# Attention of a two-layer graph network: four experts' scores from explicit queries and keys in 32-row strips of TensorE, instead of products through u

## Chip, cores and metric

The kernel runs on one core of one Trainium2 chip. The metric is the device time of one execution in microseconds; the time before is the median of three runs.

## What is computed

The input holds 128 graphs of 128 tokens with 256 features. Four stages follow one another: a graph block, a mixture of feed-forward experts, a second graph block, and an attention block. Only the last one is touched by the change. In the reference it is

```python
xn = (x - mean) / jnp.sqrt(var + EPS) * norm_w
gate = jax.nn.softmax(xn @ router_w.T + router_b, axis=-1)
xc = xn.reshape(B, T, C, DC)                        # C = 4 chunks of DC = 64 features
qkv = jnp.einsum('btcd,ekd->btcek', xc, qkv_w)      # E = 4 experts, H = 2 heads, DH = 32
attn = jnp.einsum('bcehtd,bcehsd->bcehts', q, k) * scale
attn = jax.nn.softmax(attn, axis=-1)
y = jnp.einsum('bcehts,bcehsd->bcehtd', attn, v)
y = jnp.einsum('btced,eod->btceo', y, proj_w) + proj_b
out = jnp.einsum('btceo,bte->btco', y, gate).reshape(B, T, D)
return residual + out @ out_w.T
```

So every graph has 32 attention matrices of 128x128: 8 pairs of chunk and head, times 4 experts.

## The kernel before

`attention` works on groups of NU = 4 graphs (W = 512 tokens), G = 32 groups. `attention_order` writes out one list of uses for a group; every engine walks that same list, and `turns` runs it with parts of the neighbouring groups mixed in (a use marked -1 belongs to the group before, +1 to the one after). The list has 32 steps, one for each graph b and pair q. `turns` puts two groups in the body of a loop, the rest before and behind it. What a step has:

- **u** (L2037, L2039): the query and key weights are multiplied once, at the start, to one 64x64 matrix for each expert and head. It is kept in a high and a low part (Ah, Al), in a rounded 32-bit format (F32R). A u use makes, for one expert and 512 tokens, two products of 512 columns; ACT copies the result's high part to uh (L1912), DVE subtracts to get the low part ul (L1850).
- **score** (L2053, L2055): two products of 512 columns (4 experts x 128 queries) with 128 rows of features, high and low parts in the rows. The negated row maxima come in as one row of ul, which a DMA (L1627) writes there. ACT takes the exponential (L1918).
- **nat** (L2008): the same scores in the other orientation, from up (L1990) and xz, for the row maxima alone; DVE reduces them (L1838).
- **value** (L2066, L2071): 4 products into four 32-column strips of TensorE for the sums of the exponentials (sums), 4 more for the weighted values (av). These and all products on xT are plain 32-bit products.
- shared work of a group: transposes (rows, L1979), router (L1996), v (L2014), the reciprocal of the sums (L1829), spread (L2079, L1857), projection (proj, L2087) and the final product (fin, L2096, L2098, added by DVE on L1863).

The six one-bank PSUM tiles `banks` go round over all uses that need one (`Turn.BANKS`), so a use waits for whoever read its bank six uses before:

```python
    for use in order:
        if use[1] in READER or use[1] in ("score", "nat"):
            bank[use] = len(bank) % BANKS
```

## Time and profile before

| what | value |
|---|---|
| median of 3 runs | 5994.66 us (5988.18 to 5998.2) |
| span of the profiled execution | 5980.0 us |
| graph block, experts, second graph block | 0 to 2980.8 us (first constant of attention is fetched at 2980.81) |
| first and last score product (L2053) | 3054.4 and 5945.6 us |
| busy over the span | PE 92%, PEld 68%, DVE 59%, ACT 45%, POOL 22% |

The profiled execution's own time is its span; it lies 14.7 us below the median of the runs. PE is TensorE's matrix product, PEld its loading of the stationary operand, DVE VectorE, ACT ScalarE, POOL GpSimd. A 32-bit product (128x128 by 128xN) stands in the trace as two matmul rows and two load rows, an F32R product as one of each. A row that says "x8" merges eight instructions in a row; its time runs from the first one's start to the last one's end.

### The profile page before, as it was taken

The page shows a single profiled execution, that of the slowest core. Times are in us where ns is not written, and L with a number is a line of the kernel's source. Part 1 is how long each engine was busy: PE and PEld are TensorE (multiplying, and loading weights), DVE is VectorE, ACT ScalarE, POOL GpSimd, SP SyncE. Part 2 cuts the span into 40 slices and gives each one's busy share as a digit, 9 for nine tenths or more (in the row PEclk, how much of TensorE's full clock was granted, in tenths as well). Part 3 has the DMA queues.
Part 4 walks back from the last instruction along what each step waited for, and adds up shares of the span by engine and source line. Part 5 has one row for each costly group of instructions (what it writes and reads, how often), then busy time and mean ns, then how long its engine had stood idle before and what let it go on. Part 6 is the DMA issues. An engine that isn't in the chain of part 4 may idle for free. (4 is left out here: it accounts for less than half of the span.)

```text
span 5980.0 us, 111066 instructions
## 1 busy us (share of the span) xinstructions
PE 5510.4 (92%) x37508; PEld 4060.5 (68%) x37508; DVE 3554.7 (59%) x7276; ACT 2714.5 (45%) x4787; POOL 1297.8 (22%) x1479
## 2 busy tenths in 40 slices
PE   6777778999999699999989999999999999999998
PEld 5666666888888488888756666666666666666665
DVE  4555652222222488878667666776676676666765
ACT  1111111111111255555456666666666666666665
POOL 2333331111111233344211111111111111111110
PEclk8878888999999799999989999999999999999999
DMA  3433322212121122122100000000000000000000
GB/s 70 73 62 64 71 64 77 60 57 58 61 51 36 62 67 61 61 61 62 51 12 13 13 15 11 17 13 13 17 13 13 17 13 13 13 13 17 13 13 12
DMA packets 209208, 224.63 MB, mean 38 GB/s; under 512 B 27792, under 2 KB 191632, under 8 KB 208720
## 3 DMA queue, kind: packets, MB, share of 16 engines
q1 hardware_dynamic: 190816, 180.57, 11.2%
q0 software_dynamic: 17920, 37.84, 2.5%
q8 instruction: 287, 4.70, 0.3%
q14 instruction: 185, 1.52, 0.1%
HBM read 128.10 MB, written 88.29 MB: 36 GB/s over the span
## 5 line engine op out<-in xcount | busy, mean ns | idle before, releaser
L1850 DVE TENSOR_TENSOR d_ul<-d_bank,d_uh 64x512 fp32r<-64x512 f32 x1024 | 697.4, 685 | 681.2 <-ACT d_uh L1912 669.9
L1912 ACT ACTIVATE d_uh<-d_bank 128x512 fp32r<-128x512 f32 x1024 | 611.4, 597 | 353.3 <-PE d_bank L2039 342.2
L1838 DVE TENSOR_REDUCE d_mx<-d_bank 128x4 f32<-128x512 f32 x1024 | 686.8, 684 | 129.3 <-PE d_bank L2008 113.3
L1918 ACT ACTIVATE d_pt<-d_bank 128x512 f32<-128x512 f32 x1024 | 613.0, 599 | 306.8 <-PE d_bank L2055 282.7
L2053 PE MATMUL d_bank<-d_uh,d_xs 128*128 128x512 f32 x1024 | 500.9, 489 | 95.1 <-issue 67.3
L855 PE MATMUL b_yp<-b_w,b_mid 128*128 128x256 f32 x2560 | 562.1, 380 | 2.0 <-issue 1.4
L855 PEld LDWEIGHTS b_yp<-b_w,b_mid 128*128 128x128 f32 x2560 | 483.3, 190 | 74.5 <-issue 10.6
L766 ACT ACTIVATE b_mid<-b_mp,b_b 128x512 f32<-128x512 f32 x160 | 110.2, 689 | 808.6 <-PE b_mp L129 808.6
L1287 PE MATMUL c_yp<-c_w,c_hid 128*128 128x256 f32 x2048 | 465.0, 380 | 0.9 <-DVE c_x L1187 0.9
L2037 PE MATMUL d_bank<-d_xs,d_Ah 128*128 128x512 f32 x1024 | 463.2, 452 | 0.0
L2008 PE MATMUL d_bank<-d_up,d_xz 128*128 128x512 f32 x1024 | 444.5, 435 | 4.3 <-DVE d_mx L1838 3.1
L2066 PE MATMUL d_sums<-d_pt,d_ones 128*32 128x128 f32 x8192 | 435.4, 284 | 4.6 <-PE d_bank L1979 1.2
L1287 PEld LDWEIGHTS c_yp<-c_w,c_hid 128*128 128x128 f32 x2048 | 384.3, 190 | 65.1 <-issue 16.1
L2066 PEld LDWEIGHTS d_sums<-d_pt,d_ones 128*32 128x32 f32 x8192 | 164.9, 108 | 375.5 <-issue 328.5
L2071 PE MATMUL d_av<-d_pt,d_v 128*32 128x128 f32 x8192 | 412.1, 273 | 0.0
L2055 PE MATMUL d_bank<-d_ul,d_xo 128*128 128x512 f32 x1024 | 407.9, 398 | 0.0
L2039 PE MATMUL d_bank<-d_xs,d_Al 128*128 128x512 f32 x1024 | 407.8, 398 | 0.0
L1697 POOL CAST d_xo<-d_xz 64x512 fp32r<-64x512 f32 x128 | 78.1, 610 | 1494.2 <-PE d_bank L2055 998.1
L1892 ACT ACTIVATE d_up<-d_bank 128x512 fp32r<-128x512 f32 x512 | 301.5, 597 | 133.9 <-PE d_bank L1990 133.9
L2053 PEld LDWEIGHTS d_bank<-d_uh,d_xs 128*128 128x128 f32 x1024 | 196.2, 192 | 242.2 <-issue 150.5
L730 POOL DMA_INDIRECT b_xg<-x1n_rows,b_ids x160 | 152.5, 953 | 853.3 <-DMA b_ids<-token_of_slot 814.5
L815 DVE TENSOR_TENSOR b_y<-b_yp,b_b 128x512 f32<-128x512 f32 x80 | 55.4, 692 | 441.3 <-PE b_yp L855 441.3
(222 smaller groups left out, 11055.7 us busy)
## 6 DMA issues: line engine op xcount, KB each, us to landing
expert_rows<-b_y SPq DMA_DIRECT2D x40, 512.0 KB, 2.7
a_x<-in_x SPq DMA_DIRECT2D x32, 512.0 KB, 7.8
x_rows<-a_x SPq DMA_DIRECT2D x32, 512.0 KB, 6.6
x1n_rows<-a_x1n SPq DMA_DIRECT2D x32, 512.0 KB, 8.2
b_w<-in_ew SPq DMA_DIRECT2D x16, 1024.0 KB, 5.6
c_x<-x_rows SPq DMA_DIRECT2D x32, 512.0 KB, 3.9
x_rows<-c_x SPq DMA_DIRECT2D x32, 512.0 KB, 2.9
d_x<-x_rows SPq DMA_DIRECT2D x32, 512.0 KB, 4.0
```

Source lines behind the costliest of these rows:

```text
L855: last = nc.tensor.matmul(yp[g.u][t // 2][:, t % 2, :], mid[g.u][:, f, t * P:(t + 1) * P], w2[e.u][:, f, :], start=(f == 0), stop=(f == FT ...
L1287: last = nc.tensor.matmul(yp[t // 2][:, t % 2, :], hid[g.u][:, f, t * P:(t + 1) * P], w2[:, f, :], start=(f == 0), stop=(f == FT - 1))
L1838: nc.vector.tensor_reduce(mx[:, q, b, :], bank_of(use)[:, :].rearrange("p (e s) -> p e s", e=E1), AX.X, ALU.max, negate=True).then_inc(mx_ ...
L1850: ins = nc.vector.tensor_tensor(ul[q % 2][r, :, e, :], bank[r, :].rearrange("p (b t) -> p b t", b=NU), uh[q % 2][r, :, e, :].bitcast(F32), ...
L1912: nc.scalar.activation(uh[q % 2][:, :, e, :], bank[:, :].rearrange("p (b t) -> p b t", b=NU), ACT.Copy).then_inc(uh_ok.sem, 1)
L1918: nc.scalar.activation(pt[k % 4][:, :, :].rearrange("p e t -> p (e t)"), bank_of(use)[:, :], ACT.Exp, scale=SCALE).then_inc(e_ok.sem, 1)
L2008: nc.tensor.matmul(bank[:, :], xz[:, q // NH, b * P:(b + 1) * P], up[k // 8 % 2][:, b, :, :].rearrange("p e s -> p (e s)"), start=True, st ...
L2037: nc.tensor.matmul(bank[:, :], Ah[:, h * E1 + e, :, :].rearrange("p k i -> p (k i)"), xs[g.u][:, c, :], start=True, stop=False)
L2053: nc.tensor.matmul(bank[:, :], xs[g.u][:, c, b * P:(b + 1) * P], uh[q % 2][:, b, :, :].rearrange("p e s -> p (e s)"), start=True, stop=False)
L2055: nc.tensor.matmul(bank[:, :], xo[:, c, b * P:(b + 1) * P], ul[q % 2][:, b, :, :].rearrange("p e s -> p (e s)"), start=False, stop=True)\
L2066: nc.tensor.matmul(sums[R * e:R * (e + 1), b * P:(b + 1) * P], ones[:, q, :], pt[k % 4][:, e, :], start=(k == 0), stop=(k == NS - 1))
L2071: last = nc.tensor.matmul(av[R * e:R * (e + 1), b * P:(b + 1) * P], v[:, b, c // 2, c % 2, e, h, :], pt[k % 4][:, e, :], start=True, stop= ...
```

## The change

The u products, their high and low parts, up, xz, xo and the DMA of the maxima go. In their place:

- **qk**: queries and keys of a pair of chunks are made explicitly in 32 bits, 8 uses in a group, each with two products of 512 columns that use 64 rows of TensorE each and write both banks of the tile `bank`. ACT copies them to qT or kT, 1024 columns in one instruction (one of the eight is DVE's).
- **score** is now one use for a pair of chunk and head and all four graphs (8 in a group, called rounds below): for every graph and every expert a product of 32 rows (strip e of the array, bank e of the four-bank tile S) that adds the maximum (`sel`, F32R), and one of 32 rows from kT and qT (32 bits). ACT takes the exponential in two instructions of 1024 columns.
- **nat** is one use for the same, 16 products of 32 rows into the same S, three rounds ahead of the score. DVE reduces it in two instructions of 1024 columns. Before a score can write S, both reductions of the nat before must be done; before a nat can, both exponentials of the score.
- **turned**: the maxima of two pairs are transposed through PE and copied by DVE (4 in a group).
- All other uses share the two banks of `bank`, each waiting for the reader of the one before. spread, v, rows and proj handle twice as much at a time, fin two graphs. The projection's copy moves from ACT to DVE.
- The list is rewritten (`jobs`); two more groups stand outside the loop.

```diff
@@ -1325,57 +1325,64 @@
+    jobs = [
+        [(0, "qk", 2, "k"), (0, "v", 1, 0)],
+        [(0, "turned", 1), (0, "qk", 3, "q"), (0, "v", 1, 1)],
+        [(0, "qk", 3, "k"), (0, "gates"), (1, "rows")],
+        [(-1, "spread", 0), (1, "qk", 0, "q"), (0, "turned", 2), (1, "router")],
+        [(-1, "spread", 1), (1, "qk", 0, "k"), (-1, "spread", 2)],
+        [(-1, "spread", 3), (1, "qk", 1, "q"), (0, "turned", 3)],
+        [(-1, "proj"), (1, "qk", 1, "k"), (1, "v", 0, 0)],
+        [(-1, "fin", 0), (1, "qk", 2, "q"), (1, "turned", 0), (-1, "fin", 1), (1, "v", 0, 1)],
+    ]
...
+    for i in range(CH):
+        group, k = (0, i - 1) if i else (-1, CH - 1)
+        ahead = (0, "nat", i + 3) if i + 3 < CH else (1, "nat", i + 3 - CH)
+        order.append((0, "score", i))
+        order += after_score[i]
+        order.append(jobs[i][0])
+        order += after_first[i]
+        order.append((group, "value", k, 0))
+        early = Turn.reader(jobs[i][0]) == "dve"
+        if early:
+            order += [jobs[i][1], ahead, (group, "value", k, 1)]
+        else:
+            order += [(group, "value", k, 1), ahead, jobs[i][1]]
+        if i == 0:
+            order.append((-1, "sums"))
+        order += jobs[i][2:]
...
-    BANKS = 6
-    order = attention_order()
...
+    def reader(use):
+        return "dve" if use[1:] == ("qk", 3, "k") else Turn.READER[use[1]]
...
+        if what in ("score", "nat"):
+            return ("S",)
+        if what in ("rows", "qk", "v", "spread", "proj"):
+            return (0, 1)
...
-        xTr = sb("xTr", [P, CP, W], F32R)
-        xs = [sb(f"xs{u}", [P, C1, W], F32R) for u in range(2)]
-        xz = sb("xz", [P, C1, W], F32R)
-        xo = sb("xo", [P, C1, W], F32R)
-        up = [sb(f"up{j}", [P, NU, E1, P], F32R) for j in range(2)]
-        uh = [sb(f"uh{h}", [P, NU, E1, P], F32R) for h in range(2)]
-        ul = [sb(f"ul{h}", [P, NU, E1, P], F32R) for h in range(2)]
-        v = sb("v", [P, NU, CP, 2, E1, NH, DH])
-        mx = sb("mx", [P, CH, NU, E1])
-        mxT = [sb(f"mxT{u}", [P, P], F32R) for u in range(2)]
+        qkT = [sb(f"{k}T", [P, CH, W]) for k in "qk"]
+        mx = [sb(f"mx{k}", [P, E1, R]) for k in range(2)]
+        mxT = [sb(f"mxT{k}", [P, P], F32R) for k in range(2)]
...
-        pt = [sb(f"pt{k}", [P, E1, P]) for k in range(4)]
+        pt = [sb(f"pt{k}", [P, E1, W]) for k in range(2)]
...
-        banks = [pb(f"bank{k}", [P, W]) for k in range(Turn.BANKS)]
+        S = pb("S", [P, E1, W])
+        bank = pb("bank", [P, 2, W])
...
+                        i = use[2]
+                        r, m = i % 2, mx[i // 2 % 2]
+                        dve.wait_ge(nat_ok.sem, nat_ok.at(g, i + 1))
+                        if r == 0 and not (isinstance(g.n, int) and g.n == 0 and i < CH // 2):
+
+                            p = i // 2
+                            dve.wait_ge(wrote_bank, t.value((use[0], "turned", p - 2) if p >= 2
+                                                            else (use[0] - 1, "turned", p + 2), "pe"))
+                        for k in range(2):
+                            nc.vector.tensor_reduce(m[:, 2 * k:2 * k + 2, NU * r:NU * r + NU],
+                                                    S[:, 2 * k:2 * k + 2, :].rearrange("p e (b s) -> p e b s", b=NU),
+                                                    AX.X, ALU.max, negate=True).then_inc(mx_ok.sem, 1)
...
+                        i = use[2]
+                        act.wait_ge(s_ok.sem, s_ok.at(g, i + 1))
+                        act.wait_ge(a_ok.sem, a_ok.at(g, 2 * (i - 1)))
+                        for k in range(2):
+                            nc.scalar.activation(pt[i % 2][:, 2 * k:2 * k + 2, :], S[:, 2 * k:2 * k + 2, :], ACT.Exp,
+                                                 scale=SCALE).then_inc(e_ok.sem, 1)
...
+                    if other[1] == "score":
+                        pe.wait_ge(e_ok.sem, e_ok.at(g, 2 * (other[2] + 1)))
+                    elif other[1] == "nat":
+                        pe.wait_ge(mx_ok.sem, mx_ok.at(g, 2 * (other[2] + 1)))
...
+                    elif what == "qk":
+                        _, _, p, kind = use
+                        free(t, use, (use[0], "rows"))
+                        for r in range(2):
+                            last = nc.tensor.matmul(bank[:, r, :], wT[half_of(r), KIND[kind], p % NH, :],
+                                                    xT[half_of(r), p // NH, :], start=True, stop=True)
+                        wrote(last)
...
                     elif what == "nat":
-
+                        i = use[2]
+                        free(t, use, (use[0], "qk", i // 2, "q"), (use[0], "qk", i // 2, "k"))
+                        for b in range(NU):
+                            for e in range(E1):
+                                last = nc.tensor.matmul(S[:, e, tokens(b)], qkT[0][rows_of(e), i, tokens(b)],
+                                                        qkT[1][rows_of(e), i, tokens(b)], start=True, stop=True)
+                        last.then_inc(nat_ok.sem, 1)
...
+                    elif what == "turned":
+                        p = use[2]
+                        free(t, use)
+                        pe.wait_ge(mx_ok.sem, mx_ok.at(g, 4 * p + 4))
+                        wrote(nc.tensor.transpose(bank[:, 1, 0:P], mx[p % 2][:, :, :].rearrange("p e r -> p (e r)"),
+                                                  ident[:, :]))
+                    elif what == "score":
+
+                        i = use[2]
+                        free(t, use, (use[0], "turned", i // 2))
+                        m = mxT[i // 2 % 2]
+                        for b in range(NU):
+                            for e in range(E1):
+                                nc.tensor.matmul(S[:, e, tokens(b)], sel[rows_of(e), NU * (i % 2) + b, :],
+                                                 m[rows_of(e), :], start=True, stop=False)
+                            for e in range(E1):
+                                last = nc.tensor.matmul(S[:, e, tokens(b)], qkT[1][rows_of(e), i, tokens(b)],
+                                                        qkT[0][rows_of(e), i, tokens(b)], start=False, stop=True)
+                        last.then_inc(s_ok.sem, 1)
...
+                        two = slice(2 * bp * P, 2 * (bp + 1) * P)
+                        for e in range(E1):
+                            nc.tensor.matmul(sums[rows_of(e), two], ones[:, i, :], pt[i % 2][:, e, two],
+                                             start=((i, bp) == (0, 0)), stop=((i, bp) == (CH - 1, 1)))
...
-                    elif what == "u":
-
-                        q, e = use[2] // E1, use[2] % E1
-                        c, h = q // NH, q % NH
-                        if use[2] == 0:
-                            pe.wait_ge(xs_low.sem, xs_low.done(g))
-                            pe.wait_ge(xs_high.sem, xs_high.done(g))
-                        bank = bank_for(t, use)
-                        nc.tensor.matmul(bank[:, :], Ah[:, h * E1 + e, :, :].rearrange("p k i -> p (k i)"),
-                                         xs[g.u][:, c, :], start=True, stop=False)
-                        wrote(t, nc.tensor.matmul(bank[:, :], Al[:, h * E1 + e, :, :].rearrange("p k i -> p (k i)"),
-                                                  xs[g.u][:, c, :], start=False, stop=True), use)
-                    elif what == "score":
-
-
-                        b, q = k % NU, k // NU
-                        c = q // NH
-                        if b == 0:
-                            was_read(pe, t, *[(0, "u", E1 * q + e) for e in range(E1)])
-                            pe.wait_ge(row_in[q % 2], 16 * (NU * g.n + q // 2 + 1))
-                            if q % NH == 0:
-                                pe.wait_ge(xo_ok.sem, xo_ok.at(g, c + 1))
-                        bank = bank_for(t, use)
-                        nc.tensor.matmul(bank[:, :], xs[g.u][:, c, b * P:(b + 1) * P],
-                                         uh[q % 2][:, b, :, :].rearrange("p e s -> p (e s)"), start=True, stop=False)
-                        nc.tensor.matmul(bank[:, :], xo[:, c, b * P:(b + 1) * P],
-                                         ul[q % 2][:, b, :, :].rearrange("p e s -> p (e s)"), start=False, stop=True)\
-                          .then_inc(s_ok.sem, 1)
```

How the list falls on the engines, at two places.

PE, one steady step of before, just behind the loop's start (uh and ul are u's parts, xs and xo the features, pt the exponentials):

```order
L2037 MATMUL d_bank<-d_xs,d_Ah 128x512
L2039 MATMUL d_bank<-d_xs,d_Al 128x512
L1960 REGISTER_ALU
L2053 MATMUL d_bank<-d_uh,d_xs 128x512
L2055 MATMUL d_bank<-d_ul,d_xo 128x512
L2066 MATMUL d_sums<-d_pt,d_ones 32x128 x4
L2071 MATMUL d_av<-d_pt,d_v 32x128 x4
```

PE, the middle of a round of after (the score of round 4 stands ahead of it; the first row is a spread), with what each waits for:

```order
L2045 MATMUL d_bank<-d_rech,d_spread 128x512 [waits d_dve_read_bank]
L2045 MATMUL d_bank<-d_rech,d_spread 128x512
L2021 MATMUL d_sums<-d_pt,d_ones 32x256 [waits d_e_ok]
L2021 MATMUL d_sums<-d_pt,d_ones 32x256 x3
L2024 REGISTER_ALU
L2029 MATMUL d_av<-d_pt,d_v 32x128 [waits d_y_ok]
L2029 MATMUL d_av<-d_pt,d_v 32x128 x7
L1610 REGISTER_ALU [waits d_act_read_bank]
L1967 MATMUL d_bank<-d_xT,d_wT 128x512 [waits d_dve_read_bank]
L1967 MATMUL d_bank<-d_xT,d_wT 128x512
L1991 MATMUL d_S<-d_kT,d_qT 128x128 [waits d_dve_read_bank,d_act_read_bank,d_e_ok]
L1991 MATMUL d_S<-d_kT,d_qT 128x128 x15
```

What was one score of one graph beside one u is now a nat of four graphs, held by the exponentials (d_e_ok), with the next use of `bank` and half of a value use ahead of it.

DVE before, from the loop's start, around the statistics of the next group:

```order
L1850 TENSOR_TENSOR d_ul<-d_bank,d_uh 64x4x128
L1829 RECIPROCAL d_rec<-d_rec 128x128
L74 ISA
L1739 BN_STATS d_stats<-d_x 128x6 x4
L1741 ISA
L1742 ISA
L1745 BN_AGGR d_mv<-d_stats 128x2 x4
```

DVE of after, rounds 6 and 7 (d_oT is the projection's copy, d_mx the maxima, d_mxT their transpose, d_res the final sum):

```order
L1825 CAST d_mxT<-d_bank 128x128
L1835 COPY d_oT<-d_bank 128x1024
L1729 BN_STATS d_stats<-d_x 128x6 x4
L1735 BN_AGGR d_mv<-d_stats 128x2 x4
L1818 TENSOR_REDUCE d_mx<-d_S 128x2x4 x2
L1842 TENSOR_TENSOR d_res<-d_bank,d_res 128x512
L1818 TENSOR_REDUCE d_mx<-d_S 128x2x4 x2
L1825 CAST d_mxT<-d_bank 128x128
L1842 TENSOR_TENSOR d_res<-d_bank,d_res 128x512
```

The maxima of round 6 now stand behind the projection's copy and the statistics; the transpose's copy and the second final sum of round 7 stand behind the maxima of that round.

## Rows read from the trace of the kernel before

**Rows 1.** windows view, attention: us, busy (x) by engine, granted clock
```profile
3041.00:5960.00 2919.00, 2808.86 (x25019) 1804.37 (x25017) 2018.40 (x3561) 1846.46 (x3370) 464.02 (x652) 0.98 0.04 14
```

**Rows 2.** line L2053: ns min/median/max, first and last start us
```profile
L2053 PE MATMUL d_bank<-d_uh,d_xs x1024: 387/397/1416, 3054.4 to 5945.6; 128*128 128x512 f32 x171
```

**Rows 3.** timeline of PE, one step: start, us, engine, line, form, count
```profile
4067.52 0.60 PE L1979 MATMUL d_bank<-d_ident,d_xn 128*128 128x128 f32 x4
4068.05 0.43 PE L2066 MATMUL d_sums<-d_pt,d_ones 128*32 128x128 f32 x8
4068.29 0.40 PE L2071 MATMUL d_av<-d_pt,d_v 128*32 128x128 f32 x8
4068.62 0.50 PE L2079 MATMUL d_bank<-d_rech,d_spread 128*128 128x512 f32 x1
4068.95 0.40 PE L2037 MATMUL d_bank<-d_xs,d_Ah 128*128 128x512 f32 x1
4069.19 0.39 PE L2039 MATMUL d_bank<-d_xs,d_Al 128*128 128x512 f32 x1
```

**Rows 4.** timeline of PEld, the same step
```profile
4068.04 0.16 PEld L2066 LDWEIGHTS d_sums<-d_pt,d_ones 128*32 128x32 f32 x8 [0.17 <-issue]
4068.18 0.24 PEld L2071 LDWEIGHTS d_av<-d_pt,d_v 128*32 128x32 f32 x8
4068.62 0.19 PEld L2079 LDWEIGHTS d_bank<-d_rech,d_spread 128*128 128x128 f32 x1 [0.20 <-issue]
4068.73 0.19 PEld L2037 LDWEIGHTS d_bank<-d_xs,d_Ah 128*128 128x128 f32 x1
```

**Rows 5.** timeline of PE, the loop's jump back, twice
```profile
3864.61 0.79 PE L2053 MATMUL d_bank<-d_uh,d_xs 128*128 128x512 f32 x1 [4.64 <-issue]
...
4048.32 0.79 PE L2053 MATMUL d_bank<-d_uh,d_xs 128*128 128x512 f32 x1 [4.72 <-issue]
```

**Rows 6.** windows view, behind that jump
```profile
4047.50:4054.30 6.80, 5.98 (x11) 3.81 (x12) 2.80 (x6) 3.23 (x6) 0.00 (x0) 0.50 0.02 5
```

**Rows 7.** timeline of PE, the router (L1996)
```profile
4077.25 1.84 PE L1996 MATMUL d_bank<-d_rw,d_xT 128*128 128x4 f32 x16
```

**Rows 8.** line L1946, set-up, 32-row loads: ns min/median/max
```profile
L1946 PEld LDWEIGHTS d_bank<-d_y x16: 281/328/329, 2989.0 to 2995.1; 32*128 32x128 f32 x16
```

**Rows 9.** timeline, last products of the run, one engine after another
```profile
5969.24 0.59 PE L2098 MATMUL d_bank<-d_pbo,d_gateT 128*128 128x256 f32 x2
5969.87 0.43 DVE L1863 TENSOR_TENSOR d_res<-d_bank,d_res 128x256 f32<-128x256 f32 x1 [6.93 <-PE d_bank L2098]
5970.35 0.30 PEld L2096 LDWEIGHTS d_bank<-d_owT,d_oT 128*128 128x128 f32 x2 [0.92 <-DVE d_res L1863]
```

**Rows 10.** lines by form, 3100 to 5900 us: count, busy us, mean ns, idle
```profile
L1838 DVE TENSOR_REDUCE d_mx<-d_bank 128x4 f32<-128x512 f32 x979 | 657.5, 684 | 126.4 <-PE d_bank L2008 110.6 <-DVE d_res L1863 7.1
L1918 ACT ACTIVATE d_pt<-d_bank 128x512 f32<-128x512 f32 x983 | 588.5, 599 | 293.9 <-PE d_bank L2055 270.3
...
L1829 DVE RECIPROCAL d_rec<-d_rec 128x128 f32<-128x128 f32 x124 | 115.5, 932 | 0.0
...
L1759 DVE SCALAR_TENSOR_TENSOR d_xn<-d_xn,d_rs,d_nw 128x256 f32<-128x256 f32 x120 | 62.3, 577 | 1.0
...
L1863 DVE TENSOR_TENSOR d_res<-d_bank,d_res 128x256 f32<-128x256 f32 x120 | 48.6, 405 | 0.0
...
L1739 DVE BATCH_NORM_STATS2 d_stats<-d_x 128x6 f32<-128x256 f32 x120 | 40.0, 390 | 0.0
...
L1842 DVE CAST d_mxT<-d_bank 128x128 fp32r<-128x128 f32 x31 | 8.4, 272 | 0.0
...
L1896 ACT ACTIVATE d_ex<-d_lg 128x16 f32<-128x16 f32 x30 | 6.2, 208 | 0.0
```

**Rows 11.** timeline of PE, final products and half a projection
```profile
4003.25 1.02 PE L2096 MATMUL d_bank<-d_owT,d_oT 128*128 128x256 f32 x4
...
4079.83 1.94 PE L2087 MATMUL d_bank<-d_y,d_wp 128*64 128x512 f32 x8
```

More of the change, by code:

```diff
@@ new lines, in pair_of, with place_of @@
+def pair_of(i):
+    p = i // 2
+    return p // NH, p % NH, i % 2
+def place_of(c, h):
+    return 2 * (NH * (c // 2) + h) + c % 2
+def attention_order():
+    jobs = [
[3 rows of a table added]
+        [(-1, "spread", 0), (1, "qk", 0, "q"), (0, "turned", 2), (1, "router")],
[4 rows of a table added]
+    ]
+    after_score = [
+        [(1, "normalise"), (1, "normalise again")],
+        [],
+        [(-1, "high part")],
+        [],
+        [(2, "load")],
+        [],
+        [],
+        [],
+    ]
+    after_first = [
+        [],
+        [(-1, "inverse", b) for b in range(NU)] + [(-1, "gate sums")],
+        [(-1, "low part"), (0, "residual"), (1, "scale")],
+        [],
+        [(1, "exp gates")],
+        [],
+        [(2, "statistics")],
+        [],
+    ]
+    order = []
+    for i in range(CH):
[14 more added lines that the diff above has]
+        order += jobs[i][2:]
@@ L1379, in attention_order @@
     return order
 class Turn:
-    READER = {"rows": "act", "up": "act", "v": "act", "gates": "act", "proj": "act",
-              "router": "dve", "max": "dve", "u": "dve", "spread": "dve", "fin": "dve"}
-    BANKS = 6
-    order = attention_order()
-    bank = {}
-    for use in order:
-        if use[1] in READER or use[1] in ("score", "nat"):
-            bank[use] = len(bank) % BANKS
-    WHOLE = (-1, 0, 1)
+    READER = {"rows": "act", "qk": "act", "v": "act", "gates": "act",
+              "router": "dve", "turned": "dve", "spread": "dve", "proj": "dve", "fin": "dve"}
@@ new lines, with banks @@
+    WHOLE = (-1, 0, 1, 2)
+    @staticmethod
+    def reader(use):
+        return "dve" if use[1:] == ("qk", 3, "k") else Turn.READER[use[1]]
+    @staticmethod
+    def banks(use):
+        what = use[1]
+        if what in ("score", "nat"):
+            return ("S",)
+        if what in ("rows", "qk", "v", "spread", "proj"):
+            return (0, 1)
+        if what in ("router", "gates"):
+            return (0,)
+        if what == "turned":
+            return (1,)
+        if what == "fin":
+            return (use[2],)
+        return ()
@@ L1402, in __init__ @@
             if use[1] in Turn.READER:
-                reader = Turn.READER[use[1]]
+                reader = Turn.reader(use)
                 n["pe"] += 1
@@ L1865, in body @@
+                        read(t, nc.vector.tensor_tensor(rows, bank[:, k, :].rearrange("p (b d) -> p b d", b=2), rows,
+                                                        ALU.add), use)
+                        if k == 1:
                             was_read(dve, t, use)
```

564 lines of the change are left out of this document (214 added, 350 removed).

## Prediction

> **What bounds the kernel now.** I read the windows first: from 3041 to 5960 us PE is busy for 2808.9 of 2919 us at a granted clock of 0.98, DVE for 2018.4, ACT for 1846.5 [rows 1]. Then the line of the scores: 1024 of them from 3054.4 to 5945.6 us [rows 2], so 2.826 us a step and 90.4 us for a group of 32 steps, 2894 us for all. Only this stretch can change much; the 2981 us of the other stages stay.
>
> The timeline of PE shows what fills a step [rows 3]. F32R products of 512 columns follow each other by 0.24 us. The eight rows of the sums (four 32-bit products in four column strips) take 0.24 us until the eight of av start: 30 ns for each load and matmul; at a transpose's spacing (below) eight in a row would take 0.86. Changing the shape of the array costs: four transposes, 0.107 us apart ((0.60 - 0.28) / 3, 0.28 being one's length), would be issued by 4067.95, and the sums start at 4068.05, so 0.10 us into the strips; av is issued by 4068.53, but the next load only starts at 4068.62 [rows 4], and L2037, due at 4068.53 + 0.24, starts at 4068.95: 0.2 us out of them [rows 3]. Nothing else stands between the products: this stage is PE's from end to end, except at the loop's jump back. That comes every 183.7 us, two groups; PE then stands for 4.7 us [rows 5] and the next 6.8 us run at clock 0.50, the 1.2 GHz level [rows 6]. I count a jump as 8 us: 4.7 idle and 3.4 lost.
>
> **The change: PE's work shrinks, and a chain takes its place.** Gone are, per group, 64 products of 512 for u, 32 for nat, 64 for scores and 16 for up: 176 x 0.24 = 42 us, all on the path. What comes has row strips, of which the trace shows none side by side. Bounds: as fast as column strips, 30 ns a pair of load and matmul [rows 3], or one behind another as in the router, whose 16 pairs of full width are (1.84 - 0.25) / 15, about 0.11 us apart, 0.25 being the length of one [rows 7]. A load of 32 rows is not shorter than a full one (328 ns at the low clock [rows 8]), so all the gain must come from strips side by side. I take 30 ns, since column strips are the only strips the trace has, and since by the code the four row strips load from different partitions; the other end is a rival.
>
> With that: a score use has 16 F32R products and 16 of 32 bits in two passes, 48 pairs, 1.44 us; a nat 32 pairs, 0.96. Half a value use: sums of 256 columns, as long as one final product, 0.43 us ((1.02 - 0.38) / 3 = 0.213 a row, two rows each [rows 11]), and av 0.48: 0.91. A qk or v: two half-height products side by side, 0.86 (1.71 if not). spread 0.46, rows 0.86, projection 2 x 1.7 (1.94 less tails [rows 11]), half a fin 6 x 0.43 = 2.56, router 1.84.
>
> The readers work on 1024 columns now, which no row has. DVE: (684 - 272) / 384 = 1.07 ns a column, so 684 + 549 = 1.23 us; ACT: (599 - 208) / 496 = 0.79, so 1.00 us [rows 10]. Lower ends are these; upper ends are two 512s, 1.37 and 1.20. Handing over: a product's result is readable 0.17 us after its issue, the reader starts 0.04 us on, and PE's load starts 0.05 us after the reader ends [rows 9].
>
> S is one tile for score and nat, so each round is a chain: score, exponentials, nat, maxima, next score. Without anything between it is 1.54 + 0.22 + 2.00 + 0.05 + 1.06 + 0.22 + 2.46 + 0.05 = 7.6 us. But PE has a use of `bank` and half a value or more ahead of the nat. From the score's last issue, in us:
> - Round 0: qk 1.06 with its change of shape, both value halves 1.92, then nat 1.06: 4.04; maxima 2.73. Round: 1.54 + 4.04 + 2.73 = 8.3. normalise (four instructions of 577 ns [rows 10] and four lighter ones) is done by then.
> - Round 1: DVE copies the transpose and then has four reciprocals of 932 ns [rows 10], free at 4.6; nat was issued at 3.4. The maxima start late: 8.7.
> - Round 2: gates wait for DVE's copy of the qk, nat issued at 4.1: 8.4.
> - Rounds 3, 4, 5: spread, value half, then the qk waits for DVE's spread (0.65 + 0.22 + 1.23 + 0.05 = 2.15), nat issued at 4.1, maxima done at 6.8. Round 4: 8.4. In round 3 value half, turned and router (3.3) outlast the maxima: 9.0. In round 5 the next score needs the transpose that DVE copies behind them: 8.7.
> - Round 6: the projection 3.6, its copy on DVE to 5.1, only then the qk; nat issued at 7.1: 11.4. The statistics (4 x 390 ns and less) lie in that wait.
> - Round 7: fin 2.8, value half, qk, nat issued at 5.9, maxima done at 8.6, transpose copied by 8.9, only then the second fin to 11.5, its reading by DVE, and v until 13.4: 15.0.
>
> The sum is 77.9, say 78 us a group, of which PE works some 67 with changes of shape. ACT (16 exponentials, 12 copies of 1024, 10 short ones: about 34 us) and DVE (about 42) hide in it. 32 x 78 = 2496, and 14 jumps at 8 us make 2608, against 2894: -286. The first score should come some 8 us sooner than at 3054, as three nats replace 32 ahead of it, each of the 32 bounded by DVE's 684 ns, while eight uses of `bank` replace products that had six banks; I bound this by -20 and +15. The DMAs of the maxima (256) and POOL's copies fall away, but none lay on the path. The profiled execution gives 5980 - 294 = 5686; the median of the runs lies 14.7 higher: **5700 us**. A measurement of this kernel can tell about 0.2%, 12 us, from no change.
>
> **The page on strips.** The rows above have no four row strips; by them the price is 30 ns. The Trainium skill, TensorE: Matmul & The Clock Gate, section Measured speedup vs the span model, gives 3.07x, not 4x, for four strips of 32 rows at 512 columns. An estimate from that and the router's spacing is 115 / 3.07 = 37 ns; 640 pairs a group would add 4.8 us, and the sum would be 5854 us.
>
> **Rivals.**
> - *Strips one behind another* (ends slower). If the loads of 128 columns queue, score and nat take 80 x 0.115 = 9.2 us a round instead of 2.4, 54 us more a group, and the halves of qk on the path some 6 more: 32 x 60 = 1920, 7620 us. It decides from 294 / 32 / 640, some 14 ns a pair, on: above 44 ns the change loses. For it: loads of full width stand 0.11 us apart. Against: eight column loads take 0.16 us together [rows 4]. 8%.
> - *A strip's load waits for its own product* (ends slower). A pass then costs 0.107 + 0.107 in a strip: nat 1.71, score 2.36 us, 1.67 more a round, 428 in all: 6130 us. Against: L2037's load starts at 4068.73 while L2079 still streams [rows 3, 4], full width over full width. The Trainium skill, same page, section The mechanism, has it that loads overlap products in flight only where the row group differs, which would give this; the trace disagrees for the full array, and shows nothing of strips. 5%.
> - *The clock falls once more a group.* PE now waits in every round. It fell behind a gap of 4.7 us [rows 5, 6]; my longest gap is 1.9, in round 7. One or two stretches of 6.8 us at 1.2 GHz add 3.4 to 6.8 us a group: 5810 to 5920 us. 12%.
> - *A shorter chain.* If changes of shape hide in waits, and copies overlap, 74 us a group: 5570 us. 13%.
> - *Gain eaten up*: pairs of about 44 ns, or each reader's work of 1024 columns at its upper end and more waits for `bank`: about 5990 us. 4%.
>
> **Numbers.** The forecast has 58%, its own range 5600 to 5850. The range runs from the shorter chain, less the gain at the start and some of the change of shape, to beyond the fallen clock: 5470 to 5970; it leaves out the two slow rivals and part of the last. Faster: 58 + 12 + 13 and half of the last, 85%. Same 2%. Slower: 8 + 5 %, 13%.
>
> **What would show it.** In the profile after: PE busy 80 to 88% of the stage, clock still 0.95 or more; score rows (L2007, L2010) 1.4 to 1.5 us for 48 matmuls; DVE waiting for L1991 and PE's score for DVE's maxima (L1818) in most rounds; loop turns 164 us apart (2 x 78 + 8). It is wrong in its base if the 32 nat matmuls take over 1.4 us; wrong in the chain if a group lies outside 73 to 84 us with strips as priced; wrong in the clock if its mean in the stage is below 0.93.

## The result, and the profile after

| | before | after |
|---|---|---|
| median (4 runs each, same chip) | 5996.43 us (5988.18 to 6003.37) | 5567.23 us (5564.45 to 5578.54) |
| ratio | | 0.9289 [0.9276, 0.9302] |
| span of the profiled execution | 5980.0 us | 5564.3 us |
| first score product | 3054.4 us | 3040.9 us |

Faster by 7.1%. From span to span it is 415.7 us less where the forecast's sum had 294: 122 us more, and 33 us outside the forecast's own range of 5600 to 5850, though inside the whole range of 5470 to 5970.

The windows of the stage, after (as in [rows 1]: length, then busy time and count of PE, PEld, DVE, ACT and POOL, then the granted clock, the DMA share and GB/s):

```profile
3041.00:5500.00 2459.00, 2126.41 (x36661) 1425.27 (x36660) 1193.96 (x1729) 1075.35 (x1257) 296.25 (x398) 0.98 0.05 15
...
3100.00:5400.00 2300.00, 1987.71 (x34077) 1330.63 (x34069) 1123.23 (x1637) 998.43 (x1168) 279.67 (x377) 0.98 0.05 15
```

PE is busy for 86% of the first stretch, against 96% in [rows 1]; DVE for 49% against 69, ACT for 44% against 63. So no engine is full: that points to a chain that sets the time. The groups of instructions by form, from 3100 to 5400 us, say where the chain runs (idle time, and what ended it, stands last):

```profile
L1818 DVE TENSOR_REDUCE d_mx<-d_S 128x8 f32<-128x1024 f32 x468 | 549.4, 1216 | 461.7 <-PE d_S L1991 461.7
L1889 ACT ACTIVATE d_pt<-d_S 128x1024 f32<-128x1024 f32 x466 | 451.8, 1021 | 456.2 <-PE d_S L2010 456.2
...
L2007 PE MATMUL d_S<-d_mxT,d_sel 32*128 32x128 f32 x3740 | 302.9, 313 | 196.9 <-DVE d_mx L1818 109.4 <-issue 46.5 <-DVE d_mxT L1825 41.0
...
L1967 PE MATMUL d_bank<-d_xT,d_wT 64*128 64x512 f32 x932 | 274.7, 667 | 38.7 <-DVE d_y L1831 29.3 <-DVE d_oT L1835 9.4
L1991 PE MATMUL d_S<-d_kT,d_qT 32*128 32x128 f32 x7456 | 273.4, 283 | 0.0
...
L2063 PE MATMUL d_bank<-d_owT,d_oT 128*128 128x256 f32 x464 | 125.1, 392 | 40.9 <-DVE d_mxT L1825 40.9
...
L1798 DVE RECIPROCAL d_rec<-d_rec 128x128 f32<-128x128 f32 x116 | 98.0, 907 | 0.0
```

DVE's idle time ahead of the maxima ends with nothing but the nat, ACT's ahead of the exponentials with nothing but the score. 197 of PE's 312 idle us in this stretch (2300 - 1987.71) stand before the score's first product (L2007): 109.4 end with the maxima, 41.0 with the copy of their transpose, and the 46.5 that end with nothing in the profile are the loop's jumps. That is the loop of the score's S, ACT, the nat's S and DVE. The readers' lengths were priced at 1.23 and 1.00 us; they are 1.22 and 1.02.

Round 1 of a steady group on PE, with the score of round 1 first and that of round 2 last (start, us, engine, line, form, count, and in brackets the idle time ahead and what ended it):

```profile
4219.26 0.33 PE L2007 MATMUL d_S<-d_mxT,d_sel 32*128 32x128 f32 x4 [1.41 <-DVE d_mx L1818]
4219.43 0.44 PE L2010 MATMUL d_S<-d_qT,d_kT 32*128 32x128 f32 x8
4219.62 0.31 PE L2007 MATMUL d_S<-d_mxT,d_sel 32*128 32x128 f32 x4
...
4220.80 0.33 PE L1998 MATMUL d_bank<-d_ident,d_mx 128*128 128x128 f32 x1
4221.06 0.64 PE L2021 MATMUL d_sums<-d_pt,d_ones 128*32 128x256 f32 x8
4221.52 0.62 PE L2029 MATMUL d_av<-d_pt,d_v 128*32 128x128 f32 x16
4222.07 1.13 PE L1967 MATMUL d_bank<-d_xT,d_wT 64*128 64x512 f32 x4
4223.13 1.17 PE L1991 MATMUL d_S<-d_kT,d_qT 32*128 32x128 f32 x32
4224.23 0.64 PE L2021 MATMUL d_sums<-d_pt,d_ones 128*32 128x256 f32 x8
...
4227.01 0.33 PE L2007 MATMUL d_S<-d_mxT,d_sel 32*128 32x128 f32 x4 [0.64 <-DVE d_mx L1818]
```

And DVE in the same round:

```profile
4221.17 0.29 DVE L1825 CAST d_mxT<-d_bank 128x128 fp32r<-128x128 f32 x1 [1.96 <-PE d_bank L1998]
4221.38 3.38 DVE L1798 RECIPROCAL d_rec<-d_rec 128x128 f32<-128x128 f32 x4
4224.67 2.29 DVE L1818 TENSOR_REDUCE d_mx<-d_S 128x8 f32<-128x1024 f32 x2
```

How to read it: the four products of 32 rows that add the maxima and the four 32-bit ones (two passes, x8) of one graph take 0.36 us to the next graph's, 12 pairs, about 30 ns each, in the rest of the score 0.33. (A pair, or pass, is one load row and one matmul row.) From the score's start to the next use is 1.54 us, from the nat's start to the next 1.10. The nat was issued by 4224.23, but DVE had its four reciprocals until 4224.7, and only then the maxima: the next score starts 0.05 us behind them.

Starts of the rounds of two neighbouring groups, as measured on the rows of L2007, against the sum's rounds:

| round | 0 | 1 | 2 | 3 | 4 | 5 | 6 | 7 | group |
|---|---|---|---|---|---|---|---|---|---|
| forecast, us | 8.3 | 8.7 | 8.4 | 9.0 | 8.4 | 8.7 | 11.4 | 15.0 | 77.9 |
| group from 4287.3 (a jump at its end) | 8.13 | 7.75 | 8.30 | 8.72 | 8.29 | 8.49 | 11.23 | 19.43 | 80.3 |
| group from 4209.5 (a jump ahead of it) | 9.75 | 7.75 | 8.31 | 8.80 | 8.40 | 8.57 | 11.24 | 14.94 | 77.8 |

Rounds 0 to 6 of the one and round 7 of the other make a group without a jump: 75.85 us.

### The profile page after: what moved, and what is told of

The parts are those of the page before. It is cut to its first block and busy times, and to the rows that moved or that the text cites. A ratio compares the mean times of both kernels' runs of the same rounds, so it can differ in the third digit from the quotient of the medians.

```text
span 5564.3 us, 121964 instructions
## 1 busy us (share of the span) xinstructions
PE 4849.6 (87%) x49748; PEld 3694.4 (66%) x49748; DVE 2729.0 (49%) x5445; ACT 1951.2 (35%) x2675; POOL 1123.4 (20%) x1220
## 5 line engine op out<-in xcount | busy, mean ns | idle before, releaser
L1818 DVE TENSOR_REDUCE d_mx<-d_S 128x8 f32<-128x1024 f32 x512 | 601.1, 1216 | 514.4 <-PE d_S L1991 514.3
L1889 ACT ACTIVATE d_pt<-d_S 128x1024 f32<-128x1024 f32 x512 | 496.4, 1021 | 497.9 <-PE d_S L2010 497.9
L2007 PE MATMUL d_S<-d_mxT,d_sel 32*128 32x128 f32 x4096 | 331.8, 313 | 212.6 <-DVE d_mx L1818 120.2
L2007 PEld LDWEIGHTS d_S<-d_mxT,d_sel 32*128 32x128 f32 x4096 | 207.5, 191 | 290.7 <-DVE d_mx L1818 186.2
L2010 PE MATMUL d_S<-d_qT,d_kT 32*128 32x128 f32 x8192 | 386.8, 304 | 0.0
L1991 PEld LDWEIGHTS d_S<-d_kT,d_qT 32*128 32x128 f32 x8192 | 252.4, 186 | 161.9 <-issue 128.1
L1967 PE MATMUL d_bank<-d_xT,d_wT 64*128 64x512 f32 x1024 | 304.0, 671 | 43.7 <-DVE d_y L1831 30.1
L2021 PE MATMUL d_sums<-d_pt,d_ones 128*32 128x256 f32 x4096 | 331.2, 395 | 0.0
L2010 PEld LDWEIGHTS d_S<-d_qT,d_kT 32*128 32x128 f32 x8192 | 329.2, 194 | 0.0
L1991 PE MATMUL d_S<-d_kT,d_qT 32*128 32x128 f32 x8192 | 301.3, 283 | 2.8 <-ACT d_pt L1889 1.8
L563 PE MATMUL a_yp<-a_w,a_mid 128*128 128x256 f32 x1024 | 272.4, 424 | 0.8 <-ACT a_mid L512 0.8
```

What stands on the lines that cost most here:

```text
L563: last = nc.tensor.matmul(yp[t // 2][:, t % 2, :], mid[g.u][:, f, t * P:(t + 1) * P], w2[:, f, :], start=(f == 0), stop=(f == H0 // P - 1))
L1818: nc.vector.tensor_reduce(m[:, 2 * k:2 * k + 2, NU * r:NU * r + NU], S[:, 2 * k:2 * k + 2, :].rearrange("p e (b s) -> p e b s", b=NU), AX. ...
L1889: nc.scalar.activation(pt[i % 2][:, 2 * k:2 * k + 2, :], S[:, 2 * k:2 * k + 2, :], ACT.Exp, scale=SCALE).then_inc(e_ok.sem, 1)
L1967: last = nc.tensor.matmul(bank[:, r, :], wT[half_of(r), KIND[kind], p % NH, :], xT[half_of(r), p // NH, :], start=True, stop=True)
L1991: last = nc.tensor.matmul(S[:, e, tokens(b)], qkT[0][rows_of(e), i, tokens(b)], qkT[1][rows_of(e), i, tokens(b)], start=True, stop=True)
L2007: nc.tensor.matmul(S[:, e, tokens(b)], sel[rows_of(e), NU * (i % 2) + b, :], m[rows_of(e), :], start=True, stop=False)
```

## Experiments

The ratios are each to runs of the kernel before on the same chip, so that they compare with 0.9289; 1% of it is 60 us.

**no_max_added.** The 16 products of a score that add the maximum go.

```diff
-                            for e in range(E1):
-                                nc.tensor.matmul(S[:, e, tokens(b)], sel[rows_of(e), NU * (i % 2) + b, :],
-                                                 m[rows_of(e), :], start=True, stop=False)
```

> Leaves out the 16 selection products of each score (L2007), so that the row maximum is not subtracted before the exponential; the transposes of the maxima stay. Theory A (score lies on the chain of every round, and its price is the number of load and matmul pairs times 28 ns): a graph's part of a score falls from 0.334 to about 0.23 us, 0.43 us a round, 8 x 32 x 0.43 = 110 us less than the changed kernel, 5457 us. Theory B (the maxima on DVE are what ends each round, so PE's own work counts little): under 30 us less.

Measured 5433.75 us, ratio 0.9082 [0.9065, 0.9099]: 2.1 points or 124 us under the change (theory A had 110). Every round fell, by 0.36 to 0.45 us (round 0 from 8.13 to 7.77, round 7 from 14.94 to 14.51), and the score still waits for the maxima. 16 x 28 ns is 0.45 us. So PE's score lies whole on the path although PE is not full, as the chain has it.

**nat_expert_by_expert.** The same 16 products of a nat in another order: all four graphs of an expert, then the next expert.

```diff
-                        for b in range(NU):
-                            for e in range(E1):
+                        for e in range(E1):
+                            for b in range(NU):
```

> The 16 products of a nat are issued expert by expert (four graphs in the same strip in a row) instead of graph by graph (four strips in turn); same products, same result. Theory A (products start in the order of issue, so strips overlap only if neighbours in the queue use different ones): a nat takes 32 passes of 0.107 us, 3.4 instead of 1.0 us; nat is on the chain of every round, 2.4 x 8 x 32 = 610 us more, about 6180 us. Theory B (the queue sorts them out by itself): within 20 us of the changed kernel.

Measured 6036.41 us, ratio 1.0086 [1.006, 1.0112]: the order alone gives the whole gain back, and more, about 480 us. The nat's row, with the same 32 passes as at 4223.13 above:

```profile
4305.37 2.82 PE L1991 MATMUL d_S<-d_kT,d_qT 32*128 32x128 f32 x32
4308.11 0.64 PE L2021 MATMUL d_sums<-d_pt,d_ones 128*32 128x256 f32 x8
```

2.74 us instead of 1.10 to the next use: (2.82 - 0.28) / 31 = 82 ns a pass instead of 29. 256 x 1.64 is 420 us, and the clock of the stage fell from 0.98 to 0.95; no run separates what the rest is made of. The expectation of 610 took all strips' overlap for lost; some is left where one expert follows another. So here the strips' side-by-side work depends on neighbours in the program lying in different strips.

**nat_one_strip.** All 16 products of a nat read the rows of expert 0, so all stand in one strip.

```diff
-                                last = nc.tensor.matmul(S[:, e, tokens(b)], qkT[0][rows_of(e), i, tokens(b)],
-                                                        qkT[1][rows_of(e), i, tokens(b)], start=True, stop=True)
+                                last = nc.tensor.matmul(S[:, e, tokens(b)], qkT[0][rows_of(0), i, tokens(b)],
+                                                        qkT[1][rows_of(0), i, tokens(b)], start=True, stop=True)
```

> All four experts' nat products read the rows of expert 0, so all use strip 0 of the array (the maxima of experts 1 to 3 are then those of expert 0); the order of issue, the count of instructions and the four PSUM banks are as in the changed kernel. Theory A (the gain of the strips is side-by-side work in different strips): nat 3.4 us instead of 1.0, as in the run with the order changed, about 6180 us. Theory B (a product of 32 rows is cheap by itself, whichever strip it uses): within 20 us of the changed kernel. If a strip's load also waits for its own product, 32 x 0.214 = 6.8 us a nat, 7050 us.

Measured 6594.11 us, ratio 1.1037 [1.1008, 1.1066]: some 1050 us more, between the two expectations, so the total decides nothing and the rows must. PE's timeline and the windows:

```profile
4396.39 4.68 PE L1991 MATMUL d_S<-d_kT,d_qT 32*128 32x128 f32 x32
4401.00 1.08 PE L2021 MATMUL d_sums<-d_pt,d_ones 128*32 128x256 f32 x8
...
4410.74 3.83 PE L1991 MATMUL d_S<-d_kT,d_qT 32*128 32x128 f32 x32
4414.51 0.64 PE L2021 MATMUL d_sums<-d_pt,d_ones 128*32 128x256 f32 x8
```

```profile
3100.00:6300.00 3200.00, 2966.74 (x33673) 2189.30 (x33671) 1111.61 (x1609) 986.94 (x1156) 270.14 (x376) 0.85 0.04 11
4395.00:4405.00 10.00, 10.00 (x84) 7.31 (x82) 3.62 (x4) 1.62 (x2) 0.00 (x0) 0.67 0.01 2
```

At full clock a pass takes (3.83 - 0.28) / 31 = 0.115 us, the spacing of full-width pairs in the router [rows 7]: a strip's next load does not wait for the strip's own product, which would make it 0.21. The rival's price is refuted. 256 x 2.67 = 683 us is this. The other 370 go with the clock, whose mean in the stage fell from 0.98 to 0.85: between the levels of 1.2 and 2.4 GHz that is three tenths of the time at the lower one, and the rows there look like 4401.00, where a half value's sums take 1.08 instead of 0.64 us. The fall of the clock was in neither theory. That it makes up all of the 370 is an inference; no run holds the clock and changes the strips.

**qk_one_half.** Both products of a qk read the same 64 rows, so they cannot stand side by side. The queries and keys of every second chunk are then wrong; the work is the same in number and size.

```diff
-                            last = nc.tensor.matmul(bank[:, r, :], wT[half_of(r), KIND[kind], p % NH, :],
-                                                    xT[half_of(r), p // NH, :], start=True, stop=True)
+                            last = nc.tensor.matmul(bank[:, r, :], wT[half_of(0), KIND[kind], p % NH, :],
+                                                    xT[half_of(0), p // NH, :], start=True, stop=True)
```

> Both products of a qk use read the upper 64 rows, so they use the same half of the array (queries and keys of every second chunk are then those of the first). Theory A (the two halves run side by side): a qk takes 1.71 instead of 0.86 us; seven of eight stand ahead of a nat on the chain, of which round 0 and rounds 1 to 7 take all of it: 0.86 x 8 x 32 = 220 us more at most, 190 with some of it in waits: 5760 to 5790 us. Theory B (no overlap of halves today): no difference.

Measured 5812.51 us, ratio 0.9728 [0.970, 0.9756]: 263 us more. The qk's four passes take 1.98 us instead of 1.13. 8 x 0.85 x 32 is 218 us. Most of the rest stands at the jumps: the two rounds around one are 6.1 to 9.8 us longer, 7.9 in the mean of 13, where the change has 5.7, and the stage's clock is 0.96 instead of 0.98. The expectation, 190 to 220 us, left that out. So halves of 64 rows run side by side too, and each qk is on the path, as the rounds had it.

**half_max.** Each reduction of a nat reads 512 of its 1024 columns.

```diff
-                            nc.vector.tensor_reduce(m[:, 2 * k:2 * k + 2, NU * r:NU * r + NU],
-                                                    S[:, 2 * k:2 * k + 2, :].rearrange("p e (b s) -> p e b s", b=NU),
+                            nc.vector.tensor_reduce(m[:, 2 * k:2 * k + 1, NU * r:NU * r + NU],
+                                                    S[:, 2 * k:2 * k + 1, :].rearrange("p e (b s) -> p e b s", b=NU),
```

> Each reduction of the maxima reads one expert's 512 columns instead of two experts' 1024; the maxima of experts 1 and 3 are left at zero. It takes 0.54 us off each of the two reductions, 1.08 us a round. Theory A (both PE's own work and the maxima bound the rounds; only where PE now waits for the maxima, 0.4 to 1.4 us a round, is there anything to gain): 4 to 5 us a group, 130 to 160 us less, 5410 to 5440 us. Theory B (the chain through the maxima ends every round): 8 x 1.08 x 32 = 276 us less, 5290 us.

Measured 5401.78 us, ratio 0.8983 [0.8964, 0.9001]: 183 us less. Two reductions in a row take 1.29 us instead of 2.36. Rounds 0, 4, 5 and 7 got 0.9 to 1.1 us shorter, round 1 by 0.7, round 6 by 0.5; rounds 2 and 3 by next to nothing, as there PE has the transposes of the rows and the router ahead of the next score. (The score behind round 2 does wait 0.45 us for the maxima in the change, but with half of them another wait, 0.39 us, stands in its place.) 5.15 us a group, 165 in all, somewhat more than theory A's 130 to 160; the length of the maxima counts in six rounds of eight. A bound by DVE in every round would have given 276 us.

**turned_early.** In round 7 the transpose of the maxima goes ahead of the first half value; it had stood behind the second.

```diff
-        [(-1, "fin", 0), (1, "qk", 2, "q"), (1, "turned", 0), (-1, "fin", 1), (1, "v", 0, 1)],
+        [(-1, "fin", 0), (1, "qk", 2, "q"), (-1, "fin", 1), (1, "v", 0, 1)],
...
-        [],
+        [(1, "turned", 0)],
```

> In round 7 the transpose of the next group's first maxima moves from behind the nat to ahead of the first value half, so DVE copies it before that round's maxima and not behind them; nothing is left out. Theory A (the second final product waits 1.4 us for that copy only because the copy stands behind the maxima in DVE's order): round 7 falls from 14.9 to about 13.5 us, 1.4 x 31 = 43 us less, 5524 us. Theory B (the wait only moves to the v use or to the next score, since the maxima end the round): under 10 us less.

Measured 5539.7 us, ratio 0.9223 [0.9208, 0.9238]: 39 us less (expected 43), round 7 in 13.35 us. This is where the change's longest round lost time. PE and DVE there, in the change:

```profile
4278.72 1.17 PE L1991 MATMUL d_S<-d_kT,d_qT 32*128 32x128 f32 x32
...
4280.83 0.33 PE L1998 MATMUL d_bank<-d_ident,d_mx 128*128 128x128 f32 x1
4282.57 1.13 PE L2063 MATMUL d_bank<-d_owT,d_oT 128*128 128x256 f32 x4 [1.41 <-DVE d_mxT L1825]
...
4286.21 1.13 PE L1975 MATMUL d_bank<-d_wv,d_xT 64*128 64x256 f32 x8 [0.78 <-DVE d_res L1842]
4287.27 0.33 PE L2007 MATMUL d_S<-d_mxT,d_sel 32*128 32x128 f32 x4
```

```profile
4279.96 2.36 DVE L1818 TENSOR_REDUCE d_mx<-d_S 128x8 f32<-128x1024 f32 x2 [2.41 <-PE d_S L1991]
4282.23 0.28 DVE L1825 CAST d_mxT<-d_bank 128x128 fp32r<-128x128 f32 x1
...
4285.46 0.69 DVE L1842 TENSOR_TENSOR d_res<-d_bank,d_res 128x512 f32<-128x512 f32 x1 [2.95 <-PE d_bank L2064]
```

The transpose of the maxima is done at 4281.2, its copy waits on DVE behind the maxima of the newest nat until 4282.23, and the final product for `bank` behind that copy.

**four_in_loop.** The loop's body holds four groups instead of two: 7 passes instead of 14.

```diff
-    with eng.Fori(0, G // 2 - 2) as h:
-        body(turn(Group(h, 1)))
-        body(turn(Group(h, 2)))
+    with eng.Fori(0, G // 4 - 1) as h:
+        for k in range(4):
+            body(turn(Group(h, k + 1, 4)))
```

> The loop's body holds four groups instead of two, 7 passes instead of 14; nothing is left out. Theory A (a jump back costs some 6 us whatever the body's length): 7 x 6.1 = 43 us less, 5524 us. Theory B (the cost is fetching code and goes by the number of instructions): no change, or a slower start of the loop, within 10 us.

Measured 5543.18 us, ratio 0.9228 [0.9214, 0.9242]: 37 us less for seven jumps, 5.3 us each. In the change a jump looks so (PE's timeline at two of them, and the windows behind them):

```profile
4209.51 0.33 PE L2007 MATMUL d_S<-d_mxT,d_sel 32*128 32x128 f32 x4 [3.27 <-issue]
...
4367.61 0.48 PE L2007 MATMUL d_S<-d_mxT,d_sel 32*128 32x128 f32 x4 [4.42 <-issue]
```

```profile
4209.50:4213.80 4.30, 4.29 (x56) 2.68 (x60) 0.00 (x0) 1.75 (x2) 0.00 (x0) 0.60 0.02 4
...
4367.60:4373.00 5.40, 5.39 (x60) 3.44 (x64) 0.00 (x0) 2.26 (x3) 0.00 (x0) 0.50 0.01 3
```

PE still stands for 3.3 and 4.4 us here (2.7 to 4.6 over the 13 jumps), and the 1.2 GHz level still follows, but only round 0 is under it, in which PE has slack: the two rounds around a jump together are 4.4 to 7.5 us longer, 5.7 in the mean of the 13 jumps between 3103 and 5320 us.

**both.** turned_early and four_in_loop together.

> The two edits together (the early transpose of round 7 and four groups in the loop). If each saves what it does alone and they are independent, 86 us less than the changed kernel, 5481 us; if the wait and the jump (which falls just behind round 7) hide each other, about 60 us less.

Measured 5506.35 us, ratio 0.9164 [0.915, 0.9178]: 75 us less, 39 + 37 within the intervals. In the profiled executions, from the first score to the end, it is 75 us less where the two alone have 44 and 41. The missing 10 us are about what the short stretch at half clock in round 4 costs (last section), 1.1 us each time: it comes here in 21 groups of 30 and in the change in 7. So the two waits don't hide each other, but the gains don't add up exactly.

**round_5.** The transpose of the maxima goes first in round 5 also, where it had been last.

```diff
-        [(-1, "spread", 3), (1, "qk", 1, "q"), (0, "turned", 3)],
+        [(0, "turned", 3), (-1, "spread", 3), (1, "qk", 1, "q")],
```

> In round 5 the transpose of the maxima comes first, the spread takes the place behind the first value half, and the qk goes behind the nat; nothing is left out. Theory A (that round ends 1.4 us late because PE's nat stands behind a qk that waits for DVE's spread, and the next score behind a copy that DVE makes after the maxima): nat starts when the exponentials are done, the round falls from 8.5 to about 7.5 us, 1.0 x 31 = 31 us less than the changed kernel. Theory B (PE's work bounds, so what is moved behind the nat ends the round just as late): under 10 us less.

Measured 5521.22 us, ratio 0.9243 [0.9229, 0.9256]: 27 us less (expected 31); round 5 takes 7.33 us instead of 8.49 to 8.58. 1.16 x 32 would be 37, and the interval allows either.

**tuned.** All of these, and in round 7 the second final product ahead of the second half value.

```diff
+        if i == CH - 1:
+            order.insert(-1, order.pop(-3))
```

> Four groups in the loop, the early transpose in round 7, round 5 rewritten as in the run for it alone, and in round 7 the second final product ahead of the second value half, so that DVE reads it while PE does that half. Nothing is left out. Theory A (each wait removed was on the path): 75 us for the first two as measured, 31 for round 5, 0.6 x 31 = 19 for the last, 125 us less than the changed kernel, a ratio to the kernel before of about 0.908. Theory B (PE's own 68 us a group and the maxima leave no room any more): no better than the 0.916 of the first two edits.

Measured 5400.85 us (5394.64 to 5407.38), ratio 0.9036 [0.9024, 0.9049]: 2.5 points, some 151 us, under the change, and faster than both kernels. The windows:

```profile
3100.00:5300.00 2200.00, 2013.19 (x34775) 1349.20 (x34767) 1145.99 (x1658) 1015.93 (x1190) 287.56 (x384) 0.99 0.05 16
```

PE is busy for 92%. A steady group takes 72.4 us: 1.16 less in round 5 and 2.3 less in round 7 (12.63). 30 groups of 3.5 are 104 us, and seven fewer jumps at about 5 us bring 37 more, 141; the last 10 lie within the two intervals and the first and last groups.

**before_no_low.** The kernel before without the second of u's two products, which carries the weights' low part.

```diff
-                                         xs[g.u][:, c, :], start=True, stop=False)
-                        wrote(t, nc.tensor.matmul(bank[:, :], Al[:, h * E1 + e, :, :].rearrange("p k i -> p (k i)"),
-                                                  xs[g.u][:, c, :], start=False, stop=True), use)
+                                         xs[g.u][:, c, :], start=True, stop=True), use)
```

> The kernel before, without the second product of each u use (Al times xs, L2039), so that u has its high part of the weights alone. Theory A (the stage before was PE's from end to end, so a product of 512 columns taken out gives back its spacing): 1024 x 0.23 = 236 us less than before, ratio 0.961. Theory B (ACT's and DVE's hand-overs of u are what paces a step): under 60 us less.

Measured 5849.99 us, ratio 0.9791 [0.9775, 0.9808]: 125 us less, half of 1024 x 0.24 = 246. The two groups of PE that wait, from 3100 to 5700 us, and the windows:

```profile
L2051 PE MATMUL d_bank<-d_uh,d_xs 128*128 128x512 f32 x948 | 466.3, 492 | 152.3 <-issue 101.0 <-DVE d_ul L1850 50.4
L2037 PE MATMUL d_bank<-d_xs,d_Ah 128*128 128x512 f32 x948 | 430.7, 454 | 11.3 <-DVE d_ul L1850 10.0
```

```profile
3100.00:5700.00 2600.00, 2425.39 (x22297) 1504.36 (x22300) 1884.95 (x3347) 1697.22 (x3139) 440.23 (x618) 0.97 0.05 15
```

The same stretch of the kernel before, windows and the score's group:

```profile
3100.00:5700.00 2600.00, 2506.37 (x22310) 1613.16 (x22302) 1813.54 (x3202) 1647.97 (x3008) 420.34 (x591) 0.98 0.05 14
```

```profile
L2053 PE MATMUL d_bank<-d_uh,d_xs 128*128 128x512 f32 x908 | 444.4, 489 | 85.6 <-issue 62.5 <-DVE d_ul L1850 22.2
```

PE's idle time is now 175 us of 2600 where it was 94, 81 us more, and 67 of these stand before the score: its waits for DVE's low part of u grew from 22 to 50 us, and the idle time that nothing in the profile ends from 62.5 to 101. So before, PE was the bound with little to spare: the readers of u stood close behind. That is about two thirds of the missing 121 us; the clock of 0.97 instead of 0.98 goes the same way, and where the rest goes isn't settled. The experiment says that taking this product out of PE's work in the old scheme pays half of its spacing; the change took the readers' work away with it.

## Why the prediction came out as it did

**The mechanism held.** PE's work shrinks and a chain through S takes its place: PE's idle time stands mostly before L2007, and no_max_added and half_max show that PE's and DVE's links both count, in most of the rounds where the forecast put them: the maxima count in six of eight, and round 3 is PE's, as forecast. Round 2 came out at 8.3 us as priced, but a second path that the forecast didn't have stands right beside the maxima there, as half_max shows. PE's share (80 to 88% foretold, 86% found), the clock (0.98) and the busy work of PE a group (67 foretold; 1987.71 / 2300 of 79 us, 68) agree.

**The strips' price held.** 30 ns were taken from column strips [rows 3]; row strips take 28 to 29. The Trainium skill, TensorE: Matmul & The Clock Gate, section Measured speedup vs the span model, has 3.07x for four strips of 32 rows at 512 columns, and the estimate of 37 ns from it would have cost 154 us. Here, with 128 columns and two passes for each product, one strip's pass is 0.115 us and four strips' 0.029: 4.0x by the spacing (3.3x from the first start to the last end, 3.83 against 1.17 us). For this shape the price was 29 ns, not the 37 estimated from the page; at 512 columns no run here shows it.

**The load rival fell.** In nat_one_strip all passes have one row group, and they follow each other by 0.115 us, a product's own length being 0.28 (L1991): the load of the next does run meanwhile. The Trainium skill, same page, section The mechanism, has it that a load overlaps products in flight only where the row group differs; the trace disagrees. The same section also lets a load into the background weight buffer go ahead of products in flight, and with that the trace agrees.

**The clock rival fell for the change, but is no empty threat.** The clock stood at full level through the waits of 0.4 to 1.4 us that PE now has in most rounds (1.00 from 4215 to 4287 us, for instance); it is down behind the jumps, as before. Yet a short fall that this rival named does come, in 7 groups of 30, not behind such a wait (last section); it costs some 8 us in all. In nat_one_strip and nat_expert_by_expert it fell with PE busy almost throughout.

**The sizes were off, all to one side,** by 122 us:
- *Rounds*, 46 us (29 groups took 2287.4 us from 3103.6 to 5391.0; less 74.5 for the 13 jumps they take 76.3 each, not 77.9). Half of it is round 1, the step "four reciprocals of 932 ns": in a row they take 3.38 us, not 3.73, as each starts 0.82 us behind the last, and the copy ahead of them is done 0.3 us sooner. Instructions in a row overlap a little in the trace, so their mean length is more than the distance of their starts; the latter was wanted. The same holds for the two maxima: 2.29 to 2.36 us, not 2.46. The other rounds are 0.1 to 0.3 short each.
- *The jump*, 37 us: "I count a jump as 8 us". I took the 4.7 idle and 3.4 lost of a stage that is PE's from end to end [rows 5, 6] over to one that isn't; there are also 13 in the loop, not 14. Measured 5.7.
- *The first and the last groups*, 29 us: 32 x 78 counts all groups as steady. The first takes 62.7 us, 15 less, since no fin, spread or projection of a group before stands in it. From 5391.0, where the last but one begins, to the end of the run are 173.3 us; two steady groups and what followed the last step before (31.6) would be 187.4.
- *Rounding 77.9 to 78*, 3 us, and *the start*, 5 us: the first score came 13.5 us sooner, not 8. Of this, 2 us are the stages ahead, whose end varies from run to run: attention's first statistics on DVE start at 3004.3 us before and 3002.2 after. From there to the first score it is 50.1 and 38.7 us, 11.4 sooner.

These make up the 122 us. The rival "a shorter chain", 5570 us, gave the number nearest to the result, and half of its reason came true: copies and maxima in a row do overlap. The other half did not: changes of shape cost what was priced (0.2 us out of row strips: 1.54 for the score as foretold). A group takes 75.85, midway between its 74 and the forecast's 77.9, so its closeness is in part luck: it had the group too short by 1.85 us and, like the forecast, the jumps and the first and last groups too long. The forecast's own test, a group of 73 to 84 us, stands; the loop turns of 164 us do not (4209.51 to 4367.61 is 158.1).

## What to carry to other kernels

Where a chain of engines bounds a stage, take the pitch of instructions in a row from the distance of their starts and not from their mean length, and price stalls such as a loop's jump by what the new bound makes of them. Put products that use different strips next to each other in the program: the same sixteen in another order cost the whole gain here. And in a group of uses that share one PSUM buffer, issue what feeds DVE's copy before the long reader of the next buffer can stand in front of it: two transposes, one final product and a longer loop body were worth another 2.5 points.

## What was not expected of the hardware

- **The clock falls without a gap.** In nat_one_strip PE is busy for 10.00 of 10.00 us from 4395 to 4405 us at a granted clock of 0.67, and over the stage the mean is 0.85 with PE busy for 93%. In it stand the 32 passes of a nat in a single strip, a quarter of the rows, and the clock falls while they run (4.68 us instead of 3.83). With four strips in turn the mean is 0.98 at 86% busy.
- **A short stretch at half clock in the change too.** In 7 of 30 groups round 4 takes 9.4 to 9.9 us instead of 8.3. PE has no gap ahead of it; the router's 16 products of four columns (1.85 us from 4401.81) end some 0.9 us before it. half_max has such a longer round 4 in 5 groups, no_max_added in 3, four_in_loop in 9, tuned in 10 and both in 21. The windows view, in the change:

```profile
4404.60:4408.30 3.70, 3.70 (x46) 2.14 (x42) 1.45 (x3) 2.04 (x3) 0.00 (x0) 0.54 0.00 0
```

  It costs some 1.1 us each time. Why it comes in some groups and not in others, with the same rows ahead, isn't settled.
- **Order decides the overlap of strips**: 29 ns a pass with four strips in turn, 82 with eight passes of one strip in a row, 115 with one strip alone.
